# Second attention of a decoder layer: both halves of the next batch's scores in a row, the second output product behind them

### What does this kernel compute?

```python
kv_c = kv @ W_kvc
q_c = q @ W_dq
q_nope = (q_c @ W_uq).reshape(b, lq, H, HD).transpose(0, 2, 1, 3)
q_rope = (q_c @ W_qr).reshape(b, lq, H, R).transpose(0, 2, 1, 3)
k_nope = (kv_c @ W_uk).reshape(b, lk, H, HD)
v = (kv_c @ W_uv).reshape(b, lk, H, HD)
k_rope = kv_c @ W_kr
...
scores = (jnp.einsum('bhqd,bkhd->bhqk', q_nope, k_nope) + jnp.einsum('bhqr,bkr->bhqk', q_rope, k_rope)) * scale
...
scores = jnp.where(good[:, None, :, :], scores, NEG)
attn = jax.nn.softmax(scores, axis=-1)
out = jnp.einsum('bhqk,bkhd->bqhd', attn, v).reshape(b, lq, H * HD)
return out @ W_o
```

### What does the change do?

On PE, `scores(b + 1, 1)` moves ahead of `output(b, 1)`, right behind `scores(b + 1, 0)`. On VectorE, `softmax_in` and `maxima` of both halves of the next batch stand between the two adds; the next body no longer begins with half 1. On GpSimd, both subtractions of the next batch stand at the end of the body. ScalarE's program stays as it is.

```diff
--- before.py
+++ after.py
@@ -725,13 +725,14 @@
 
             def prologue():
                 rotary(0)
-                subtract(0, 0)
+                for j in range(TT):
+                    subtract(0, j)
 
             def body(b, more):
-                subtract(b, 1)
                 if more:
                     rotary(b + 1)
-                    subtract(b + 1, 0)
+                    for j in range(TT):
+                        subtract(b + 1, j)
 
             cross(pool, prologue, body)
 
@@ -1209,14 +1210,13 @@
                 cross_prologue(lambda g: norm(0, g), lambda: latent(0), key_space,
                                lambda: keys_of(0), lambda i: rotary(0, i, i + 1))
                 dve.wait_ge(pen_step, 5)
-                softmax_in(0, 0)
-                maxima(0, 0)
+                for j in range(TT):
+                    softmax_in(0, j)
+                    maxima(0, j)
 
             def body(b, more):
-                softmax_in(b, 1)
                 if more:
                     latent(b + 1)
-                maxima(b, 1)
                 softmax_out(b, 0)
                 if more:
                     rotary(b + 1, 0, 2)
@@ -1229,8 +1229,9 @@
                     ln_dve_normalise(dve, 1, 0, 8)
                 add(b, 0)
                 if more:
-                    softmax_in(b + 1, 0)
-                    maxima(b + 1, 0)
+                    for j in range(TT):
+                        softmax_in(b + 1, j)
+                        maxima(b + 1, j)
                 else:
                     ln_dve_lo(dve, 1, 0, 2)
                     ln_dve_normalise(dve, 1, 8, 12)
@@ -1706,11 +1707,10 @@
                 transpose(b, 1)
                 if more:
                     scores(b + 1, 0)
+                    scores(b + 1, 1)
                 else:
                     ln_pe_transpose(pe, 1, 0, 2)
                 output(b, 1)
-                if more:
-                    scores(b + 1, 1)
 
             cross(pe, prologue, body)
 
```

### Where does the old version spend its time?

The page is one execution under the profiler, slowest core; times in us unless marked ns, Lnnn a source line. Parts: engine busy times, 40 slices in busy tenths (PEclk is TensorE's granted clock), DMA queues, the critical chain, the costliest instruction groups (busy, mean ns, idle before and its releaser), DMA issues.

```text
span 1085.5 us, 20507 instructions
## 1 busy us (share of the span) xinstructions
PE 1012.6 (93%) x6893; PEld 913.9 (84%) x6893; DVE 870.1 (80%) x2166; ACT 598.1 (55%) x1590; POOL 369.4 (34%) x307
## 2 busy tenths in 40 slices
PE   5899999999999999999998889999998799999985
PEld 4799999999999999999998558888887488677664
DVE  5999999999999999999998877888887674333267
ACT  4566666666666666666665465555553533233334
POOL 3343333333433333334322613233331267133300
PEclk9999999999999999999999879999999899999987
DMA  9810000000100000000000010000000512233234
GB/s 344 294 29 12 12 21 11 21 21 2 30 11 11 21 11 20 21 2 2 1 2 1 25 59 1 1 1 1 1 1 1 192 59 99 78 108 108 76 112 134
DMA packets 27465, 53.07 MB, mean 49 GB/s; under 512 B 4971, under 2 KB 15851, under 8 KB 26923
## 3 DMA queue, kind: packets, MB, share of 16 engines
q1 hardware_dynamic: 23235, 42.00, 12.0%
q0 software_dynamic: 3408, 9.34, 2.5%
q10 hardware_dynamic: 720, 0.42, 0.1%
HBM read 40.31 MB, written 16.59 MB: 52 GB/s over the span
## 4 chain that ended last, share of the span: by engine, by line
PE 70%; DVE 19%; issue 5%; ACT 2%; POOL 2%; DMA 1%; SPq 0%; ACTq 0%; POOLq 0%; DVEq 0%
PE bank L1462 12%; PE bank L1464 11%; PE bank L1463 11%; PE bank L1538 5%; PE bank L1490 4%; PE bank L1810 4%; PE bank L1527 3%; PE bank L1828 3%; PE bank L1648 3%; DVE rq L1149 3%; PE bank L1539 2%; PE bank L1489 2%; DVE xs L1187 2%; PE bank L1625 2%; PE bank L1782 2%
## 5 line engine op out<-in xcount | busy, mean ns | idle before, releaser
L659 POOL TENSOR_TENSOR qkr<-rcos,rsin 128x512 f32<-128x512 f32 x128 | 165.2, 1290 | 285.0 <-DVE rsin L1057 199.1
L797 ACT ACTIVATE qkb<-bank,bqk 128x256 f32<-128x256 f32 x256 | 107.4, 470 | 168.9 <-PE bank L1464 168.9
L1462 PE MATMUL bank<-xh,wqkh 128*128 128x256 f32 x512 | 168.9, 330 | 12.2 <-POOL wqkl L631 12.2
L1464 PE MATMUL bank<-xl,wqkh 128*128 128x256 f32 x512 | 145.0, 283 | 0.0
L1463 PE MATMUL bank<-xh,wqkl 128*128 128x256 f32 x512 | 144.8, 283 | 0.0
L1462 PEld LDWEIGHTS bank<-xh,wqkh 128*128 128x128 f32 x512 | 98.0, 191 | 15.5 <-issue 9.1
L1463 PEld LDWEIGHTS bank<-xh,wqkl 128*128 128x128 f32 x512 | 98.0, 191 | 3.2
L1464 PEld LDWEIGHTS bank<-xl,wqkh 128*128 128x128 f32 x512 | 97.7, 191 | 0.0
L1055 DVE TENSOR_TENSOR rcos<-qkb,cosT 128x512 f32<-128x512 f32 x128 | 88.6, 692 | 4.2 <-ACT qkb L797 2.6
L1057 DVE TENSOR_TENSOR rsin<-qkb,sinT 64x512 f32<-64x512 f32 x128 | 88.6, 692 | 1.8
L1056 DVE TENSOR_TENSOR rsin<-qkb,sinT 64x512 f32<-64x512 f32 x128 | 87.9, 686 | 1.7
(11 more groups left out here) (250 smaller groups left out, 2994.1 us busy)
## 6 DMA issues: line engine op xcount, KB each, us to landing
slots_x<-in_blank SPq DMA_DIRECT2D x1, 5031.0 KB, 25.4
xg<-slots_x SPq DMA_DIRECT2D x39, 129.0 KB, 2.1
qkraw<-in_wqk SPq DMA_DIRECT2D x16, 256.0 KB, 2.7
back<-token_o SPq DMA_DIRECT2D x16, 256.0 KB, 2.9
weg<-in_weg SPq DMA_DIRECT2D x1, 2816.0 KB
xraw<-in_xT SPq DMA_DIRECT2D x4, 512.0 KB, 7.7
vraw<-in_wv SPq DMA_DIRECT2D x8, 256.0 KB, 2.6
oraw<-in_wo SPq DMA_DIRECT2D x8, 256.0 KB, 3.0
```

The lines of the kernel that those rows point to most:

```text
L659: pool.tensor_tensor(qkr[:, k % 2, :, :], rcos[:, k % 2, :, :], rsin[:, k % 2, :, :], ALU.add).then_inc(rope_done, 1)
L797: ins = act.activation(qkb[:, k % 2, j, :], bQK[k % 2][:, j * T:(j + 1) * T], ACT.Identity, bias=bqk[:, bass.ds(col, 1)])
L1462: pe.matmul(dst, lh, rh, start=first, stop=False)
L1464: return pe.matmul(dst, lh, rl, start=False, stop=last)
```

### How long did it take before?

| what | value |
|---|---|
| median of 3 runs | 1090.65 us (1087.35 to 1095.83) |
| profiled execution | 1087.34 us, its span 1085.5 us, 20507 instructions |
| PE busy | 1012.6 us (93%) |
| PE weight loads busy | 913.9 us (84%) |
| DVE busy | 870.1 us (80%) |
| ACT busy | 598.1 us (55%) |
| POOL busy | 369.4 us (34%) |
| chain that ended last | PE 70%, DVE 19%, issue 5%, ACT 2%, POOL 2% |
| stretch 700 to 721 us (second attention) | PE 19.40, DVE 17.96, ACT 12.97, POOL 6.69 us busy of 21.00; granted clock 1.00 |

### What was predicted before the run?

VectorE was taken to pace the second attention. Seam 0.6 plus overlap 0.4, less part for later latents, was taken as 0.7 us for each of seven seams, 5 us in all: 1090.65 - 5 = 1085.6 us, range 1079.5 to 1092 us.

### Faster or slower?

New time over old: 0.9922, so faster.

The kernel takes 1081.7 us (median of 16 runs, 1077.07 to 1089.42) where it took 1090.93 us before (median of 16 runs, 1085.69 to 1099.86). The ratio is 0.9922 (95% interval 0.9897 to 0.9948); by this ratio 8.5 us are saved, in an interval of 5.7 to 11.2 us. The runs of either kernel scatter by 12 to 14 us, more than the gain, so it is read from sixteen runs of each and from the stage's rows. The profiled execution has a span of 1075.2 us (before 1085.5 us). A line of the old kernel has a number higher by one in the second attention of the new one.

A forecast was written before the change was run, and what follows sets the result against it.

The forecast's parts named there:

- VectorE sets the pace: Second attention, 24.0 us a batch: VectorE paces it, idle only 3.6 us a batch, each time waiting for TensorE.
- Had TensorE set the pace: Rival in the put-back experiment: TensorE and ScalarE's copies set the pace; batch stays 22.85 us, kernel about 1082 us; no chance given.
- The seam: Between two batches: swapped TensorE blocks start the sum over half 0 near 705.2 instead of 705.77, saving about 0.6 us a batch.
- The overlap: GpSimd's subtraction of half 1 no longer beside VectorE's normalisation, which took 1.62 us with it, 1.23 alone: 0.4 us more saved.
- The give-back: Query latents reach TensorE about 0.5 us later, delaying rotary products and ScalarE's copies; eats part of the gain.
- the forecast's way to a slower time: VectorE waits for rotary products, ScalarE's copies, second exponential: 1 us a batch beyond the saving, about 1098 us; over 1% slower 0.04.
- the expectation: For VectorE's and GpSimd's order alone: a batch about 25.4 us, kernel about 1101 us, 1% slower than before.

### Why the forecast held, and which terms of its sum were off

The forecast was 1085.6 us, in a range of 1079.5 to 1092 us, with 87% for a change within 1%. The kernel takes 1081.7 us, 0.8% less than before (interval 0.5% to 1.0%): right in direction, and by its ratio of 0.9922 within the 1% that had been given 87%, but the forecast saving of 5 us was a little over half of the measured 8.5 us. The mechanism was the forecast one; two of the three terms of its sum were off, and both made the saving too small.

**The main cause.** VectorE sets the pace of the second attention, and before the change it stood idle 3.60 us of each 24.00 us batch, at the seam between two batches, waiting for TensorE. TensorE's blocks there (scores of half 0, output product, scores of half 1) take the same time in either order: from the end of the last rotary part to the last block that VectorE waits for, 8.60 us before (694.50 to 703.10) and 8.57 us after (692.51 to 701.08). With both scores first, VectorE scales half 1 and takes its maxima while TensorE works on the output product, and behind the last block only the add and the statistics are left, where before the scaling and the maxima were. The sum over half 0 begins 8.51 us after the batch's first scaling instead of 9.32. And since GpSimd can subtract the maxima of half 1 earlier, its subtraction no longer runs beside VectorE's normalisation, which falls from 1.62 to 1.23 us. The batch falls from 24.00 to 22.86 us, the stage by 8.6 us.

**That VectorE sets the pace: shown, by a small margin.** With only GpSimd's subtraction put back beside the normalisation, the normalisation took 0.45 us longer, the batch 0.44 us longer (23.30 us), and the kernel 1084.57 us. Had TensorE set the pace, as the fall of its wait for the last rotary part from 9.7 to 1.7 us could suggest, the batch would have stayed at 22.86 us. That wait followed from VectorE's lateness: with the subtraction put back it was 5.0 us again. To set the pace means here that the loop which fixes the batch's length runs through VectorE's work from the add to the last rotary part; at the seam it runs through TensorE, and VectorE still waits there for 2.67 us a batch. The margin is small: behind the last rotary part TensorE starts 0.25 us later than it otherwise could. So as an estimate from these rows, VectorE's work behind the latent subtraction could be shortened by another 0.25 us or so a batch before TensorE, with ScalarE's copies, sets the pace.

**That the orders of the engines must go together: shown.** With TensorE's new order alone the kernel took 1101.28 us (ratio 1.0117), because VectorE then waits 4.11 us for the output product ahead of scores that are ready. With the new order of VectorE and GpSimd alone it took 1113.73 us (ratio 1.0199), because VectorE waits 4.09 us for scores that come last; some 1.6 us of each batch there go with a fall of TensorE's granted clock to 0.50, which had not been foreseen. The gain is not that of a better order on one engine, but of an order in which each block that TensorE ends is the one that VectorE wants next.

**The seam: term too small.** The forecast said that the long wait moves rather than goes, and put 0.6 us a batch on the seam. It was 0.81 us. The places of the blocks were right (scores of half 1 at 3.25 us behind the first scaling, measured 3.18; the output at 6.65, measured 6.63); the tail behind the output was taken too long: 2.1 us for add, statistics and latent subtraction, where the trace after has 1.88 us (701.08 to 702.96). The 1.64 us for add and statistics had been read up to the end of their last instruction. But the next one, the latent subtraction, began 1.55 us after the add's start (702.63), ahead of that end (702.72), and the sum 0.33 us after it instead of 0.4. Neighbours on VectorE overlap like this all along the trace (by 0.08 to 0.09 us between the large ones of this batch).

**The overlap: right.** Forecast 0.4 us a batch, measured 0.39 between the two traces and 0.44 by putting it back. The subtraction now stands beside the add and the statistics, which are no slower for it: they take 0.42 us and 0.74 us with it, and the same in the kernel with the subtraction put back, where no GpSimd instruction runs beside them. The Trainium skill, in "SBUF — State Buffer", section "SBUF: two separate sides", says that a VectorE instruction with two SBUF inputs and a GpSimd instruction that reads SBUF exclude each other, and that whichever starts second waits. The traces agree in which instructions are hit: the normalisation reads two SBUF tensors and is lengthened (0.39 us for 0.53 us of overlap, so 0.14 us less than the whole overlap), while the add and the scaling, which read one input from PSUM, keep 0.42 and 1.29 us beside a subtraction.

**The give-back: term too large.** The forecast took off 0.3 us a batch, since query latents that reach TensorE about 0.5 us later delay the rotary products and ScalarE's copies. They were ready later, 8.59 us behind the batch's first scaling instead of 8.27 (the end of the latent subtraction). But TensorE began the rotary products only 0.06 us later (8.65 us instead of 8.59), because before the change it was still at the weighted products when the latents were ready. The rest of the batch on VectorE grew from 11.62 to 11.68 us. What had been 1.50 us of slack further on, between the exponential of half 1 and the sum that needs it, is nearly used up, though: the exponential ended at 710.43 and the sum began at 711.93, and now they stand at 708.58 and 708.75. First before, then after:

```profile
704.31 0.41 DVE L1138 TENSOR_TENSOR qcl<-bank,qch 96x256 fp32r<-96x256 f32 x1
...
705.04 0.28 PE L1462 MATMUL bank<-qch,wqrh 96*128 96x256 f32 x1
...
709.37 1.06 ACT L890 ACTIVATE xs<-xs 128x1024 f32<-128x1024 f32 x1
...
711.93 1.21 DVE L1183 TENSOR_REDUCE xsum<-xs 128x16 f32<-128x1024 f32 x1
...
703.10 0.39 PE L1463 MATMUL bank<-qch,wqrh 96*128 96x256 f32 x1
...
707.52 1.06 ACT L891 ACTIVATE xs<-xs 128x1024 f32<-128x1024 f32 x1
...
708.75 1.21 DVE L1184 TENSOR_REDUCE xsum<-xs 128x16 f32<-128x1024 f32 x1
```

Of these 1.33 us, 1.18 us are VectorE's reaching the sum earlier (14.30 us behind the first scaling instead of 15.48), and only 0.15 us the exponential's ending later (14.13 instead of 13.98). So the forecast's way to a slower time, ScalarE's chain becoming the one that VectorE waits for, was real but stopped 0.17 us short. A saving on VectorE ahead of that sum would meet this wait too; none was tried.

**The sum.** 0.81 + 0.39 - 0.06 = 1.14 us a batch, where the forecast had 0.6 + 0.4 - 0.3 = 0.7. Over the stage, the first batch saves 0.65 us (22.10 to 21.45), the six behind it 1.14 to 1.22 us each, and the last one 0.95 us up to its normalisation: 8.6 us. The last normalisation, 1.61 us before and 1.22 us now, adds 0.39 us.

### What carries over to other kernels?

Where one engine feeds another in blocks, take the consumer's waits at the seam from the timeline, put the producer's blocks into the new order with their measured lengths, and replay the consumer's list: what is left behind the last block is what the order decides. Change the consumer's order along with the producer's, since either alone can cost more than both together bring. A delay that a reordering causes elsewhere is to be set against the slack there before anything is taken off for it; the saving itself uses up slack as well (here 1.18 of 1.50 us ahead of one sum). And where a chain of waits names one engine and the timeline another, make one instruction longer and see whether the loop grows by as much.

### What did the runs show of the hardware that was not expected?

With VectorE's and GpSimd's new order alone, TensorE's granted clock fell. Windows of one batch of that kernel (stretch: length, busy us and instructions of PE, PE weight loads, DVE, ACT, POOL, then granted clock, DMA share, GB/s):

```profile
712.20:714.80 2.60, 1.36 (x12) 1.16 (x10) 2.56 (x4) 0.98 (x2) 0.00 (x0) 1.00 0.00 0
714.80:717.10 2.30, 0.98 (x6) 0.77 (x6) 2.16 (x8) 0.60 (x1) 1.90 (x1) 0.91 0.00 0
717.10:720.40 3.30, 3.28 (x15) 3.28 (x16) 2.93 (x4) 1.50 (x3) 0.00 (x0) 0.50 0.00 0
720.40:723.70 3.30, 3.30 (x18) 3.30 (x17) 2.83 (x4) 2.52 (x5) 1.67 (x2) 0.53 0.00 0
723.70:725.40 1.70, 1.70 (x16) 1.70 (x15) 1.18 (x1) 1.60 (x4) 0.88 (x1) 1.00 0.00 0
```

TensorE had waited 1.56 us for the add and, after six products, 1.02 us for the latent subtraction. Then the granted clock stood at 0.50, the lower of the two levels (1.2 GHz), until about 723.5 us. The rotary and weighted products from 717.1 us on began 0.21 us apart instead of 0.12, and took 6.5 us up to the next transposes (717.12 to 723.63); the same products took 3.7 us after the whole change (703.10 to 706.80 us, clock 1.00). ScalarE's second copy of VO waits 0.68 us for them (it begins at 722.65), the exponential of half 1 stands behind that copy, and VectorE then waits 1.00 us for the exponential at 724.22. Behind the sum over half 0 the batch takes 15.95 us (716.99 to 732.94) where it takes 14.35 us after the whole change: 1.6 of the 2 us that the expectation lacked, and 0.3 us more are the sum's later start. That the fall of the clock costs the 1.6 us is read from this chain of waits; no run took the fall away by itself. The Trainium skill, in "TensorE: Matmul & The Clock Gate", Part 1, says that the lower level is the default and that activity releases it; the trace agrees in so far as the level fell behind these waits and rose again during the products. With TensorE's order alone changed, one wait of 1.12 us at this place left the clock at 1.00. In the kernels of before and after, the granted clock of this stage (672 to 820 us) is 1.00.
